# Gate and up projections of three of four feed forward groups as seven products of quarters, in a two-layer macaron kernel

## The diff under test

A new step (g, p, q) in groups 1 to 3 takes two chunks (2p and 2p+1) and 1024 tokens (half q), which before were four units. The 1024 input channels, the 256 hidden units and the 1024 tokens are each cut in two, and gate and up are each made of seven products of quarters (M1 to M7, four matmuls each) in place of eight. Three of the seven use sums of weight quarters, two use differences of weight quarters, written over the weights; three use sums of quarters of XT, two use differences, written over XT in place. VectorE makes the weight sums of a pair between the operations of the pair before it; those of the first two pairs are made at the start of the down tiles of group 0 and between them, the sums of XT between the units of group 0, the differences of XT ahead of the first down tile of group 0. Partial products are brought together in PSUM by accumulation and in an f32 buffer SS by VectorE. A step holds two PSUM pairs at a time (s = 0 gate, s = 1 up) and the banks P6 and P7 for M1. Group 3 is no longer interleaved: its 16 down tiles stand in one run, each followed by the statistics of the next layer norm, which ScalarE now applies. Weight loads for the attentions move with the chunks: the first ones follow pair 0 of group 3, the output projection of layer 0 follows the last down tile. Several SBUF addresses change.

```diff
...
-        for g in (1, 2):
-            for h in range(6):
-                for b in range(4):
-                    yield g, h, b
+        for g in (1, 2, 3):
+            for p in range(3):
+                for q in range(2):
+                    yield g, p, q, "q"
             for i in range(NTL):
                 yield g, i
-        for b in range(4):
-            for h in range(6):
-                yield 3, h, b
-                if h == 0 and b:
-                    for i in range(4 * b - 4, 4 * b if b < 3 else 10):
-                        yield 3, i
-        for i in range(10, NTL):
-            yield 3, i
...
+    USES = [[v for w in o for v in ((w + (0,), w + (1,)) if len(w) == 4 else (w,))] for o in ORDER]
...
+            e.wait_ge(S[("v_gs", "v_us")[w[4]]], quad(f, *w[:3]) + 1)
...
+    def pe_quad(e, f, use, w):
+        g, p, q = w[:3]
+        k, n = quad(f, g, p, q), 3 * (g - 1) + p
+        c0, c1, sums = chunk(f, 2 * p), chunk(f, 2 * p + 1), AS[f][n % 2]
+        b0, b1, bx = q * 1024, q * 1024 + 512, BX[f][q]
+        pr = (ffn_pair(f, use), ffn_pair(f, use + 1))
+        def product(out, w0, mov, start, stop):
+            for dc in range(4):
+                m = e.matmul(out, u(w0 + dc * 128, 128), mov(dc), start=start and dc == 0,
+                             stop=stop and dc == 3, skip_group_check=True)
+            return m
+        def raw(d0, b):
+            return lambda dc: XT[:, (d0 + dc) * T + b:(d0 + dc) * T + b + 512]
+        def summed(t):
+            return lambda dc: u(bx + t * 2048 + dc * 512, 512)
+        def m2(s):
+            return product(pr[s][:, 512:1024], sums[1] + s * 512, raw(0, b0), True, True)
+        def m5(s):
+            return product(pr[s][:, 0:512], sums[2] + s * 512, raw(4, b1), True, True)
+        def m1(s):
+            return product((P6, P7)[s][:, 0:512], sums[0] + s * 512, summed(0), True, True)
+        def m4(s):
+            return product(pr[s][:, 512:1024], c1 + s * 1024 + 512, raw(4, b0), False, True)
+        def m3(s):
+            return product(pr[s][:, 0:512], c0 + s * 1024, raw(0, b1), False, True)
+        def m7(s):
+            return product(pr[s][:, 512:1024], c0 + s * 1024 + 512, summed(2), False, True)
+        def m6(s):
+            return product(pr[s][:, 0:512], c1 + s * 1024, summed(1), False, True)
+        e.wait_ge(S["v_as"], 5 * (9 * f + n + 1))
+        e.wait_ge(S["v_bs"], 10 * (f + 1))
+        for s in range(2):
+            ffn_freed(e, f, use + s)
+            m2(s).then_inc(S["p_m2"], 1)
+            m5(s).then_inc(S["p_m5"], 1)
+            if k:
+                e.wait_ge(S["v_w2"], 2 * k - 1 + s)
+            m1(s).then_inc(S["p_m1"], 1)
+        for s in range(2):
+            e.wait_ge(S["a_s2"], 2 * k + s + 1)
+            m4(s)
+            e.wait_ge(S["v_s25"], 2 * k + s + 1)
+            m3(s).then_inc(S["p_c"], 1)
+        for s in range(2):
+            e.wait_ge(S[("a_sc", "v_hc")[s]], k + 1)
+            m7(s)
+            m6(s).then_inc(S["p_ms"], 1)
...
+        if g == 0:
+            e.wait_ge(S["v_h"], 24 * f + NUNIT[f][(0, 5, b)])
+        else:
+            e.wait_ge(S["v_hc"], quad(f, g, 2, b // 2) + 1)
+            e.wait_ge(S["v_hs"], quad(f, g, 2, b // 2) + 1)
...
+    def act_apply(e, n):
+        p, i, q = n // 16, n % 16, n % 8
+        k = 16 * (1, 3, 4).index(p) + i
+        f = (0, 1, 2)[(1, 3, 4).index(p)]
+        e.activation(sm(C_NM + q), sm(C_MV + 2 * q), AF.Copy, scale=-1.0).then_inc(S["a_nm"], 1)
+        e.wait_ge(S["a_nm"], k + 1)
+        e.wait_ge(S["a_rs"], n + 1)
+        e.activation(sm(C_NB + q), sm(C_NM + q), AF.Copy,
+                     scale=sm(C_RS + q)).then_inc(S["a_nb"], 1)
+        e.wait_ge(S["a_nb"], k + 1)
+        if i in (2, 3):
+            e.wait_ge(S["a_ss"], 18 * (f + 1))
+        elif 4 <= i < 14:
+            x_there(e, n - 4)
+        else:
+            x_there(e, n - 2)
+        e.activation(xn_tile(n), R[:, i * D:i * D + D], AF.Identity, bias=sm(C_NB + q),
+                     scale=sm(C_RS + q)).then_inc(S["a_xn"], 1)
...
+    def act_quad(e, f, use, w):
+        g, p, q = w[:3]
+        k = quad(f, g, p, q)
+        pr = (ffn_pair(f, use), ffn_pair(f, use + 1))
+        for s in range(2):
+            x = (SXG, SXU)[s]
+            e.wait_ge(S["p_m2"], 2 * k + s + 1)
+            if g == 1 and p == 0 and q == 0:
+                e.wait_ge(S["v_h"], 24 * (f + 1))
+            if k and s == 0:
+                e.wait_ge(S["a_ss"], k)
+            elif k:
+                e.wait_ge(S["v_hs"], k)
+            e.activation(SS[:, x:x + 512], pr[s][:, 512:1024], AF.Copy).then_inc(S["a_s2"], 1)
+        e.wait_ge(S["p_c"], 2 * k + 1)
+        if k:
+            e.wait_ge(S["v_hs"], k)
+        e.activation(u(TMPS, 1024), pr[0][:, 0:1024], AF.Silu,
+                     scale=INV127).then_inc(S["a_sc"], 1)
+        e.wait_ge(S["v_gs"], k + 1)
+        e.wait_ge(S["v_hc"], k + 1)
+        e.activation(u(TMPS, 1024), SS[:, SXG:SXG + 1024], AF.Silu,
+                     scale=INV127).then_inc(S["a_ss"], 1)
...
-            if not last and g == 3 and h == 1 and b:
-                for i in range(4 * b - 4, 4 * b if b < 3 else 10):
-                    act_rs(e, 16 * (p + 1) + i)
...
+        if f < 3:
+            for i in range(13 if f == 0 else NTL):
+                act_rs(e, 16 * (FLN[f] + 1) + i)
+                act_apply(e, 16 * (FLN[f] + 1) + i)
...
+    def quarter(d, b):
+        return ap3(XT, 8 * T, d * 4 * T + b * 512, [[T, 4], [1, 512]])
+    def dve_sum_x(e, f, q, t):
+        r, c = (((0, 0), (1, 1)), ((0, 0), (0, 1)), ((1, 0), (1, 1)))[t]
+        if t == 0:
+            for i in range(8 * q, 8 * q + 8):
+                x_there(e, 16 * FLN[f] + i)
+            if f == 1:
+                e.wait_ge(S["p_wo"], 32)
+            elif f == 3:
+                e.wait_ge(S["p_pv"], 16)
+        e.tensor_tensor(ap3(U, UW, BX[f][q] + t * 2048, [[512, 4], [1, 512]]),
+                        quarter(r[0], 2 * q + r[1]), quarter(c[0], 2 * q + c[1]),
+                        op=ALU.add).then_inc(S["v_bs"], 1)
+    def dve_diff_x(e, f):
+        e.wait_ge(S["p_u"], 24 * (f + 1))
+        e.wait_ge(S["v_bs"], 10 * f + 6)
+        for q in range(2):
+            for d in range(2):
+                o, m = quarter(d, 2 * q + 1 - d), quarter(1 - d, 2 * q + 1 - d)
+                e.tensor_tensor(o, o, m, op=ALU.subtract).then_inc(S["v_bs"], 1)
+    def dve_sum_w(e, f, n, j):
+        g, p = 1 + n // 3, n % 3
+        c0, c1, sums = chunk(f, 2 * p), chunk(f, 2 * p + 1), AS[f][n % 2]
+        def part(c):
+            return ap3(U, UW, c, [[1024, 2], [1, 512]])
+        def out(t):
+            return ap3(U, UW, sums[t], [[512, 2], [1, 512]])
+        if j == 0:
+            for h in (2 * p, 2 * p + 1):
+                e.wait_ge(S[f"gu{h}"], 16 * (4 * f + g + 1))
+            if n >= 2:
+                e.wait_ge(S["p_ms"], 2 * (18 * f + 2 * (n - 2) + 2))
+        if j == 3:
+            e.wait_ge(S["v_as"], 5 * (9 * f + n) + 3)
+        o, a, b, op = ((out(1), c1, c1 + 512, ALU.add), (out(2), c0, c0 + 512, ALU.add),
+                       (out(0), c0, c1 + 512, ALU.add),
+                       (part(c0 + 512), c0 + 512, c1 + 512, ALU.subtract),
+                       (part(c1), c1, c0, ALU.subtract))[j]
+        e.tensor_tensor(o, part(a), part(b), op=op).then_inc(S["v_as"], 1)
+    def dve_quad(e, f, use, w):
+        g, p, q = w[:3]
+        k = quad(f, g, p, q)
+        n = 3 * (g - 1) + p + 1
+        ahead = [j for j in ((0, 1, 2) if q == 0 else (3, 4))] if 2 <= n < 9 else []
+        pr = (ffn_pair(f, use), ffn_pair(f, use + 1))
+        slab = SLAB[f][p][q]
+        for s in range(2):
+            x = SS[:, (SXG, SXU)[s]:(SXG, SXU)[s] + 512]
+            w2 = SS[:, (SXG, SXU)[s] + 512:(SXG, SXU)[s] + 1024]
+            e.wait_ge(S["p_m5"], 2 * k + s + 1)
+            e.wait_ge(S["a_s2"], 2 * k + s + 1)
+            e.tensor_tensor(x, pr[s][:, 0:512], x, op=ALU.add).then_inc(S["v_s25"], 1)
+            e.wait_ge(S["p_m1"], 2 * k + s + 1)
+            e.wait_ge(S["v_s25"], 2 * k + s + 1)
+            e.tensor_tensor(w2, (P6, P7)[s][:, 0:512], x,
+                            op=ALU.subtract).then_inc(S["v_w2"], 1)
+            for j in ahead[s:s + 1]:
+                dve_sum_w(e, f, n, j)
+        e.wait_ge(S["p_c"], 2 * k + 2)
+        e.wait_ge(S["a_sc"], k + 1)
+        e.tensor_tensor(u(slab + 1024, 1024), u(TMPS, 1024), pr[1][:, 0:1024],
+                        op=ALU.mult).then_inc(S["v_hc"], 1)
+        for j in ahead[2:]:
+            dve_sum_w(e, f, n, j)
+        for s in range(2):
+            x0 = (SXG, SXU)[s]
+            e.wait_ge(S["p_ms"], 2 * k + s + 1)
+            e.wait_ge(S["v_w2"], 2 * k + s + 1)
+            e.tensor_tensor(bass.AP(SS, x0, [[SW, 128], [512, 2], [1, 512]]),
+                            ap3(pr[s], 1024, 0, [[512, 2], [1, 512]]),
+                            bass.AP(SS, x0 + 512, [[SW, 128], [0, 2], [1, 512]]),
```

(200 more changed lines are left out.)

198 lines of the change are left out of this document (102 added, 96 removed).

## The computation

```python
# _L0_ffn_ref and _L1_ffn_ref are the same; DIM = 1024, HIDDEN = 3072, SCALE = 1/127
wg = _dequant(w_gate, x.dtype)
wu = _dequant(w_up, x.dtype)
wd = _dequant(w_down, x.dtype)
gate = jnp.einsum('bsd,hd->bsh', x, wg)
up = jnp.einsum('bsd,hd->bsh', x, wu)
h = jax.nn.silu(gate) * up
return jnp.einsum('bsh,dh->bsd', h, wd)
...
x = x + 0.5 * _L0_ffn_ref(_layernorm(x, axis=-1), L0_ffn_w_gate, L0_ffn_w_up, L0_ffn_w_down)
x = x + _L0_attn_ref(_layernorm(x, axis=-1), L0_attn_Wq, L0_attn_Wk, L0_attn_Wv, L0_attn_Wo)
x = x + 0.5 * _L0_ffn_ref(_layernorm(x, axis=-1), L0_ffn_w_gate, L0_ffn_w_up, L0_ffn_w_down)
x = x + 0.5 * _L1_ffn_ref(_layernorm(x, axis=-1), L1_ffn_w_gate, L1_ffn_w_up, L1_ffn_w_down)
x = x + _L1_attn_ref(_layernorm(x, axis=-1), L1_attn_Wq, L1_attn_bq, L1_attn_Wk, L1_attn_bk, L1_attn_Wv, L1_attn_bv)
x = x + 0.5 * _L1_ffn_ref(_layernorm(x, axis=-1), L1_ffn_w_gate, L1_ffn_w_up, L1_ffn_w_down)
```

## The kernel as it stood

| | before |
|---|---|
| median of the timed runs (2) | 2708.26 us (2707.92 to 2708.6) |
| the profiled execution's own time | 2709.71 us |
| its span, slowest core | 2708.2 us |
| TensorE busy (PE) | 2644.1 us, 98% |
| VectorE busy (DVE) | 1084.4 us, 40% |
| ScalarE busy (ACT) | 506.5 us, 19% |
| share of TensorE in the chain that ended last | 92% |
| granted TensorE clock, cores | 0.994 to 0.997 |

### Profiler output for the unedited kernel

How to read it: one execution, slowest core, us unless ns; L and a number is a source line. 1 busy time by engine, 2 the same in 40 slices (tenths; PEclk the granted TensorE clock), 3 DMA queues, 4 the chain that set the end, 5 groups by cost and what they waited for, 6 DMA issues and landing times.

```text
span 2708.2 us, 35683 instructions; the slowest of 8 cores (2698.1 to 2708.2 us)
## 1 busy us (share of the span) xinstructions
PE 2644.1 (98%) x13056; PEld 1211.2 (45%) x13056; DVE 1084.4 (40%) x1681; ACT 506.5 (19%) x964; POOL 71.1 (3%) x125
## 2 busy tenths in 40 slices
PE   6999999989999999999999999999999999999999
PEld 2444444434444444444444444444544444444444
DVE  4332334567874323235523233454244432322323
ACT  3301111234442010102210110120111121011010
POOL 0000000000000000000000000000000000000000
PEclk9999999999999999999999999999999999999999
DMA  8341414233336321321734141411011372212122
GB/s 196 45 71 33 70 32 70 49 65 63 64 62 86 61 47 24 55 34 30 102 55 70 32 71 31 78 24 24 17 32 32 55 125 47 39 32 47 24 60 88
DMA packets 203863, 151.87 MB, mean 56 GB/s; under 512 B 171184, under 2 KB 171312, under 8 KB 203696
## 3 DMA queue, kind: packets, MB, share of 16 engines
q0 software_dynamic: 30064, 90.19, 20.9%
q1 hardware_dynamic: 173632, 59.40, 11.2%
HBM read 189.41 MB, written 8.39 MB: 73 GB/s over the span
## 4 chain that ended last, share of the span: by engine, by line
PE 92%; DVE 3%; DMA 3%; issue 2%; SPq 1%; DVEq 0%; ACT 0%; ACTq 0%; POOLq 0%
PE P L261 24%; PE P L301 24%; PE P L270 24%; PE P L347 5%; PE P L533 4%; PE P L521 4%; PE P L462 2%; PE P L498 2%; PE P L358 1%; PE P L477 1%; DMA U<-U 1%; DMA R<-x 1%; DVE SM L717 1%; DVE U L823 0%; DMA U<-gu_h 0%
## 5 line engine op out<-in xcount | busy, mean ns | idle before, releaser
L261 PE MATMUL P<-XT,U 128*128 128x512 bf16 x3072 | 731.5, 381 | 9.0 <-DMA U<-gu_h 4.1
L270 PE MATMUL P<-XT,U 128*128 128x512 bf16 x3072 | 727.6, 380 | 0.0
L301 PE MATMUL P<-U 128*128 128x512 bf16 x3072 | 667.6, 379 | 0.0
L741 DVE TENSOR_TENSOR U<-U,P 128x512 bf16<-128x512 bf16 x384 | 263.9, 687 | 969.0 <-PE P L270 933.5
L588 ACT ACTIVATE U<-P 128x512 bf16<-128x512 f32 x384 | 229.1, 597 | 1612.1 <-PE P L261 1609.0
L261 PEld LDWEIGHTS P<-XT,U 128*128 128x128 bf16 x3072 | 300.9, 98 | 372.7 <-issue 16.8
L270 PEld LDWEIGHTS P<-XT,U 128*128 128x128 bf16 x3072 | 301.2, 98 | 364.6 <-issue 4.4
L301 PEld LDWEIGHTS P<-U 128*128 128x128 bf16 x3072 | 300.5, 98 | 362.5
L762 DVE SCALAR_TENSOR_TENSOR R<-P,R 128x1024 f32<-128x1024 f32 x256 | 312.6, 1221 | 313.7 <-PE P L301 313.5
L347 PE MATMUL P<-U,XT 128*128 128x512 bf16 x768 | 180.5, 384 | 13.3 <-DVE U L804 10.7
L717 DVE BATCH_NORM_STATS2 SM<-R 128x6 f32<-128x512 f32 x192 | 123.1, 683 | 17.1 <-DMA R<-x 9.8
(11 more groups left out here) (72 smaller groups left out, 925.7 us busy)
## 6 DMA issues: line engine op xcount, KB each, us to landing
U<-gu_h POOLq DMA_DIRECT2D x96, 512.0 KB, 5.8
U<-dn_h POOLq DMA_DIRECT2D x16, 1536.0 KB, 13.3
R<-x SPq DMA_DIRECT2D x16, 512.0 KB, 19.7
y<-R SPq DMA_DIRECT2D x16, 512.0 KB, 2.6
U<-wv_h POOLq DMA_DIRECT2D x2, 2048.0 KB, 25.9
U<-wq_h POOLq DMA_DIRECT2D x1, 2048.0 KB, 25.2
U<-wk_h POOLq DMA_DIRECT2D x1, 2048.0 KB, 25.6
U<-wo_h POOLq DMA_DIRECT2D x1, 2048.0 KB, 16.5
```

Source lines behind the costliest of these rows:

```text
L261: m = e.matmul(ffn_pair(f, use)[:, 0:512], u(c + dc * 128, 128), XT[:, dc * T + b * 512:dc * T + b * 512 + 512], start=dc == 0, stop=dc == 7)
L270: m = e.matmul(ffn_pair(f, use)[:, 512:1024], u(c + dc * 128, 128), XT[:, dc * T + b * 512:dc * T + b * 512 + 512], start=dc == 0, stop=dc ...
L301: m = e.matmul(pr[:, half * 512:half * 512 + 512], u(hid(f, g, h, b) + (i % 4) * 128, 128), u(WD[f] + h * 1024 + half * 512, 512), start=h ...
L741: e.tensor_tensor(u(hid(f, *w), 512), u(TMP + (un % 3) * 512, 512), ffn_pair(f, use)[:, 512:1024], op=ALU.mult).then_inc(S["v_h"], 1)
```

## Forecast, written ahead of the run

The prediction took TensorE to set the time where the change acts. From 2708 us it took 124 for matmuls and added 10, 12, 8 and 4 us of costs, giving 2618 us, range 2595 to 2655.

## Timing with the edit

Change in run time: -2.9%.

| | before | after |
|---|---|---|
| median of the timed runs | 2708.26 us | 2628.96 us |
| ratio of the two | | 0.971, 95% interval 0.9698 to 0.9723 |
| the profiled execution: own time, span | 2709.71, 2708.2 us | 2625.53, 2624.0 us |
| TensorE busy | 2644.1 us | 2528.7 us |
| VectorE busy | 1084.4 us | 1542.5 us |

The kernel is 2.9% faster, 79 us. The two medians are over all timed executions; the ratio and the times of the experiments leave out those in which the cores of one die ran at a lower clock.

What follows compares the result with a forecast made beforehand.

Steps and rivals of the forecast that it cites:

- The matmuls removed: Gate and up of groups 1 to 3: 576 matmuls fewer over 72 steps, 124 us, all on the path.
- tight handovers: Within steps, mainly the product that reads the corrected pair: 0.1 to 0.2 us lost a step, 10 us in all.
- The sums of two bf16 operands in SBUF: VectorE adds in SBUF, for which no row stood: put at 0.6 us for 1024 columns.
- A block of sums and differences ahead of the first down tile of group 0: VectorE's one-time work there makes TensorE lose 2 to 10 us in each feed forward, 12 us in all if sums are quick.
- Sixteen down tiles in one run: Last 16 down tiles: VectorE needs 2.8 us each against 2.6 on TensorE, 8 us lost over three boundaries.
- Later layer norms and weight loads around the parts: Ahead of attention: layer norm and weight loads start later, 4 us lost.
- The way in which the time could have ended on the other side: In the 72 steps: the TensorE, ScalarE, VectorE chain fails to overlap, each loses 2.1 us, about 2735 us; slower 0.03.

Runs made afterwards that it cites:

- run 3: Not a follow-up run: part of "the down tiles in one run 3 us less", meaning down tiles made in one stretch, forecast 8 us, measured 4.6 us.

## Afterwards

### Why the prediction was right, and where a term of it was too small

The main cause of the gain: 576 of TensorE's matmuls are gone from stretches in which TensorE alone sets the time. With the eighth product put back and all else left, the kernel took 2752 us where the changed kernel takes 2629 and the kernel before 2706 to 2708. The gain of 79 us is 123 us of matmuls less some 45 us of costs.

The forecast of 2618 us came within 11 us of this. That is in part luck, for errors in its costs cancelled: the seams around the parts cost 20 us more than forecast, the handovers 10 us less, and the down tiles in one run 3 us less.

- **The matmuls removed, 124 us, all on the path.** Right. Six steps (the gate and up projections of one group) went from 82.72 to 72.36 us, twelve times, 124.3 us; the eighth product brought back exactly 82.72 us.
- **VectorE has about 9 us of work in a step of 12.0, so it fits; 10 us for tight handovers.** The first is right: 12 us inside the steps of the kernel after show TensorE without a gap and VectorE busy for 9.10 us (the third time behind the length; 8.59 in the windows beside it):

```profile
427.00:439.00 12.00, 12.00 (x57) 5.36 (x56) 9.10 (x12) 3.18 (x5) 0.71 (x1) 1.00 0.53 89
```

  The 10 us were not needed: the handovers cost nothing. They are close, though. The tightest, the product of SiLU and up that must free a PSUM pair, ran in one step from 411.29 to 412.51 us; TensorE's 16 matmuls of the last four products began at 410.95, so its ninth, which waits for it, was due at 410.95 + 8 x 0.215 = 412.67. That leaves 0.16 us. The timelines of VectorE and TensorE:

```profile
411.29 1.22 DVE L982 TENSOR_TENSOR U<-U,P 128x1024 bf16<-128x1024 bf16 x1 [2.17 <-PE P L330]
```

```profile
410.95 3.62 PE L330 MATMUL P<-U 128*128 128x512 bf16 x16
```

- **The sums of two bf16 operands in SBUF, put at 0.6 us for 1024 columns without a row.** They take 0.68 us, and 1.22 us for 2048 columns. A product of 1024 columns with one f32 operand takes 1.23 us, nearly twice as long as such a sum. The Trainium skill, "VectorE: DVE Perf Modes", section "The perf-mode tier table", says that a tensor_tensor runs at twice the pace with bf16 in SBUF (1224 ns for 2048 columns), and at the plain pace with f32 or PSUM; this trace agrees, with 1219 ns for 2048 columns of bf16.
- **A block of sums and differences ahead of the first down tile of group 0, 12 us in all.** The wait is right and the total close, 13.4 us, but not for the reason forecast alone. By the terms put for a quick block (5 x 0.6 + 4 x 1.2 + 1.22 us against 7.7 of TensorE) it costs 1.3 us in each feed forward, 5 us in all; the 12 were a choice above that. Measured, the block took 3.29 + 4.62 us and began 0.94 us after TensorE's first down tile; TensorE ran through its three pairs (36 matmuls) and waited 2.33 us for VectorE, which made these down tiles 2.5 us longer in each feed forward, 10 us in all. The rest is the clock, for which the prediction had no term: in the place below the granted clock was 0.66 of 2.4 GHz in the mean over the 5 us after the idle time, so TensorE was at the lower level of 1.2 GHz for part of them, and the window counts 16 matmuls where the one behind it, at full clock, counts 25. That is 0.34 x 5 = 1.7 us, by which such stretches (45.78 us) are longer than those without a fall of the clock (44.10). One such place, in the timelines of VectorE and TensorE and in the windows of the kernel after:

```profile
1385.74 3.29 DVE L959 TENSOR_TENSOR U<-U 128x1024 bf16<-128x1024 bf16 x5
1388.95 4.62 DVE L934 TENSOR_TENSOR XT<-XT 128x2048 bf16<-128x2048 bf16 x4
1393.49 3.48 DVE L1004 SCALAR_TENSOR_TENSOR R<-P,R 128x1024 f32<-128x1024 f32 x3
```

```profile
1384.80 7.93 PE L391 MATMUL P<-U 128*128 128x512 bf16 x36
1395.06 15.23 PE L391 MATMUL P<-U 128*128 128x512 bf16 x62 [2.33 <-DVE R L1004]
```

```profile
1390.00:1395.00 5.00, 2.73 (x13) 1.06 (x11) 5.00 (x6) 0.00 (x0) 0.00 (x0) 1.00 0.00 0
1395.00:1400.00 5.00, 4.94 (x16) 1.94 (x17) 2.40 (x3) 0.00 (x0) 0.00 (x0) 0.66 0.00 0
1400.00:1405.00 5.00, 5.00 (x25) 2.27 (x24) 2.83 (x4) 0.00 (x0) 0.00 (x0) 1.00 0.00 0
```

  With the same sums and differences spread between the down tiles, all four stretches were back at 41.60 us and the kernel at 0.9663 of the time before.
- **Sixteen down tiles in one run, 8 us.** 4.6 us measured, 1.5 to 1.6 at each of three boundaries: VectorE needs 2.96 us a tile there by its timeline, more than the 2.8 put for it, against 2.6 us of TensorE. That so little is lost fits the three PSUM pairs, by which TensorE may be ahead; no run tested it. Some of what VectorE falls behind is paid later: at the linear attention TensorE waits 4.02 us for it to empty a pair, where the kernel before has 2.1.
- **Later layer norms and weight loads around the parts, 4 us.** This term was mis-sized: it is 24 us, 11.5 at the linear attention and 12.3 at the third feed forward, and it is the largest reason why the time came out at 2629 us and not at 2618. The prediction saw that layer norm and loads move later, but put the 4 us without a working, ahead of the attentions only, and did not see that both now fall into the same few microseconds. The load of 1.5 MB of down weights starts when the last down tile ends, just as the last four transposes of the next input are issued. In the DMA view of the kernel after, the transposes took 3.0 to 3.2 us from issue to landing in the 24 us before it (first fence) and 7.0 us beside it (second), with the DMA engines at 0.9 or more:

```profile
XT<-U SPq DMA_TRANSPOSE x4, 3.2
XT<-SS SPq DMA_TRANSPOSE x4, 3.0
```

```profile
U<-dn_h POOLq DMA_DIRECT2D x1, 1536.0 KB, 13.2
XT<-U SPq DMA_TRANSPOSE x4, 7.0
```

  ScalarE works in order. Its layer norm pass for tile 14 waits for an old transpose to free its buffer, and the first SiLU of the next feed forward, the table load for it included, stands behind that pass; VectorE and TensorE wait in turn. Timelines of ScalarE, VectorE and TensorE:

```profile
1303.94 1.24 ACT L714 ACTIVATE U<-R,SM 128x1024 bf16<-128x1024 f32 x1 [8.70 <-DMA XT<-U]
...
1307.61 1.28 ACT L724 ACT_TABLE_LOAD   x1
1308.91 1.58 ACT L724 ACTIVATE SS<-P 128x512 bf16<-128x512 f32 x3
```

```profile
1309.61 1.88 DVE L906 TENSOR_TENSOR U<-SS,P 128x512 bf16<-128x512 bf16 x3 [12.62 <-ACT SS L724]
```

```profile
1310.55 3.57 PE L304 MATMUL P<-XT,U 128*128 128x512 bf16 x8 [10.12 <-DVE U L906]
```

  Each of the two links was cut without the other. With the load held back until the transposes had landed (in a kernel that also held back the one at the linear attention), the 12.3 us shrank to 2.9; with the SiLU put ahead of the two passes and the load left alone, to 0.9.

At the linear attention the same happens with VectorE in ScalarE's place, but only part of the 11.5 us is explained by it. VectorE's memset of the running sum waits for the transposes of tiles 10 and 11 to leave that buffer, 12.22 us, while 2 MB of output projection are loaded. Holding the load back took that wait away, but moved the meeting to the transposes of keys and queries, for which TensorE then waited 9.87 us; 3 to 10 us came back. Two more losses stand there with and without the load held back: the 4.02 us for VectorE named above, and an earlier meeting, in which two transposes of the attention's input took 14.90 us to issue (14.62 with the load held back) beside the last weight loads of its projections. What each of them costs, and what would bring back the rest, was not tried.

```profile
537.66 0.49 DVE L1124 MEMSET SS<- 128x520 f32 x1 [12.22 <-DMA XT<-SS]
```

The way in which the time could have ended on the other side, each step losing over 1.7 us to its chain through ScalarE and VectorE, did not come: no wait of TensorE stands before a step. Its price of 2735 us for a loss of 2.1 us a step left out the other costs of the forecast; with the 24 us of these it would be 2759.

### What to carry to other kernels

Where TensorE is busy without a gap and VectorE at a third, as here, work moved from TensorE to VectorE can pay its full price in matmuls, and the step itself is easily checked: compare VectorE's work with TensorE's in one step, and each handover with the matmuls that stand between. The losses lie at the seams: when an interleaved tail becomes one run, ask which bulk load, which transposes and which in-order queue now meet there, and keep what TensorE waits for next ahead of anything that waits for a DMA. A one-time block on VectorE belongs between the tiles of the stretch that has the slack, not ahead of it.

### What the runs showed of the hardware

- A wait of TensorE can cost more than itself. The same 2.33 us of idle time lengthened the down tiles of group 0 by 2.5 us (to 44.10) in 12 of the 24 places on six cores, and by 4.2 us (to 45.78) in the other 12, where the granted clock was 0.66 over the next 5 us and the window counts 16 matmuls in place of 25. Both came in the same places of the program on different cores; why the clock fell in some and not in others stays open. After the wait of 10.12 us the clock was 0.59 over 5 us, with 13 matmuls.
- A transpose by DMA is slowed by a weight load beside it: 3.0 to 3.2 us alone, 7.0 us in the median of the four beside a load of 1.5 MB, and 13.1 us in the median of two beside the load of 2 MB that was held back. How the two share the DMA engines was not looked at.
